# A transformer block with quadratic-feature attention and two experts: fewer changes between whole-array and tiled matmuls, widened sums by halves, lists laid anew

### What does this kernel compute?

```python
def reference(x, Wq, Wk, Wv, Wo, Wr, br, W1, b1, W2, b2):      # x: (32, 256, 128)
    q, k, v = heads(_layernorm(x) @ Wq), heads(_layernorm(x) @ Wk), heads(_layernorm(x) @ Wv)
    qf, kf = taylor_exp(q), taylor_exp(k)      # [1, x / d^(1/4), vec(x x^T) / (sqrt(2) sqrt(d))], d = 16
    A = jnp.tril(jnp.einsum('bhnf,bhmf->bhnm', qf, kf))
    y = jnp.einsum('bhnm,bhme->bhne', A, v)
    z = 1.0 / (jnp.einsum('bhlf,bhlf->bhl', qf, jnp.cumsum(kf, axis=2)) + EPS)
    x = x + (y * z[..., None]).transpose(0, 2, 1, 3).reshape(b, l, 1024) @ Wo
    n = _layernorm(x)
    _, idx = jax.lax.top_k(n[:, 0, :] @ Wr + br, 2)
    h = gelu(jnp.einsum('bsd,bkde->bkse', n, W1[idx]) + b1[idx][:, :, None, :])
    o = jnp.einsum('bkse,bkef->bksf', h, W2[idx]) + b2[idx][:, :, None, :]
    return x + jnp.sum(o, axis=1) / 2
```

### Which lines change?

TensorE's list keeps all its matmuls and changes their order: the second v block stands ahead of y2, the scores s3 ahead of the last v block, and the down projection ahead of y0, which is then followed by s0 of the next iteration. The widened sums go in two transfers by pairs of heads (pairs 0 to 3, pairs 4 to 7), each for both heads of a pair, in place of two transfers by head; each has its own semaphore and waits for the normalisations of its own pairs. The lists of SyncE, ScalarE and VectorE are laid in another order. The amount of work is the same.

```diff
-    ("s1", VAL), ("v0", VAL), ("y2", OUT), ("v1", VAL),
-    ("s2", VAL), ("up", EXP), ("y3", OUT), ("v2", VAL), ("v3", VAL),
-    ("s3", VAL), ("xT", NORM), ("wo", OUT), ("y0", SUM), ("down", EXP),
+    ("s1", VAL), ("v0", VAL), ("v1", VAL), ("y2", OUT),
+    ("s2", VAL), ("up", EXP), ("y3", OUT), ("v2", VAL),
+    ("s3", VAL), ("v3", VAL), ("xT", NORM), ("wo", OUT), ("down", EXP), ("y0", SUM),
...
 # SyncE
+                def widen(h):
+                    reach_apart(sp, z_out, times(16, b, 0), w_loaded["q"])
+                    reach_apart(sp, y_normed[2 * h + 1], b - 1, w_loaded["q"])
+                    pairs = slice(h * PAIRS // 2, (h + 1) * PAIRS // 2)
+                    sp.dma_start(z_wide[:, pairs, :].rearrange("p g n -> p (g n)"),
+                                 z_dram[:, pairs].rearrange("i g n -> i (g n)").unsqueeze(1)
+                                 .broadcast_to([2, DV, PAIRS // 2 * L])).then_inc(z_widened[h], 16)
...
-                if HEAD in it.parts and (not isinstance(b, int) or b + 3 < B):
-                    reach_apart(sp, xn_done, b + 2, w_loaded["q"])
-                    sp.dma_start(x_in[nxt][:, :, :], x_v[batch(b) + 3]).then_inc(x_loaded[nxt], 16)
                 if SUM in it.parts:
-                    reach_apart(sp, z_out, times(16, b, 0), w_loaded["q"])
-                    reach_apart(sp, y_normed[PAIRS // 2 - 1], b - 1, w_loaded["q"])
-                    for i in range(2):
-                        sp.dma_start(z_wide[i * DV:(i + 1) * DV, :, :],
-                                     z_dram[i].unsqueeze(0).broadcast_to([DV, PAIRS, L])).then_inc(z_widened, 16)
+                    widen(0)
+                if isinstance(b, int) and b == 0:
+                    load_rest()
+                if SUM in it.parts:
+                    widen(1)
...
 # ScalarE
-                if OUT in it.parts:
-                    high_y(1)
                 if VAL in it.parts:
                     copy_v(0)
+                if OUT in it.parts:
+                    high_y(1)
                 if it.attends:
                     square(3)
                     square(4)
+                    square(5)
+                if VAL in it.parts:
+                    copy_v(1)
+                if OUT in it.parts:
+                    high_y(2)
...
                 if it.attends:
                     square(6)
-                    square(7)
                 if NORM in it.parts:
...
                     nc.scalar.activation(xT_hi[par][:, :], ps("xT")[:, 0:L], ACT.Copy).then_inc(xT_hi_done, 1)
+                if it.attends:
+                    square(7)
                 if VAL in it.parts:
                     copy_v(3)
...
 # VectorE
-                    reach(dve, z_widened, times(32, b, -1))
+                    reach(dve, z_widened[g // 2], times(16, b, -1))
...
+                if it.attends:
+                    add_one(0)
                 if HEAD in it.parts:
                     low_part("q", 0)
...
-                if it.attends:
-                    add_one(0)
-                    add_one(1)
-                if OUT in it.parts:
-                    normalise(0)
...
+                if OUT in it.parts:
+                    normalise(0)
+                if it.attends:
+                    add_one(1)
...
+                if OUT in it.parts:
+                    low_y(0)
                 if it.attends:
                     add_keys(0)
                 if OUT in it.parts:
-                    low_y(0)
                     normalise(1)
```

More of the change, by code:

```diff
@@ L298, in block_kernel @@
         keys_added, rowsum_copied = sem("keys_added"), sem("rowsum_copied")
-        sums_loaded, denom_done, z_done, z_out, z_widened = (
-            sem(n) for n in ("sums_loaded", "denom_done", "z_done", "z_out", "z_widened"))
+        sums_loaded, denom_done, z_done, z_out = (sem(n) for n in ("sums_loaded", "denom_done", "z_done", "z_out"))
+        z_widened = [sem(f"z_widened{h}") for h in range(2)]
         y_normed = [sem(f"y_normed{g}") for g in range(PAIRS // 2)]
@@ L369, in run @@
                                      ).then_inc(sums_loaded, 16)
-                if isinstance(b, int) and b == 0:
-                    load_rest()
+                if HEAD in it.parts and (not isinstance(b, int) or b + 3 < B):
+                    reach_apart(sp, xn_done, b + 2, w_loaded["q"])
+                    sp.dma_start(x_in[nxt][:, :, :], x_v[batch(b) + 3]).then_inc(x_loaded[nxt], 16)
                 if HEAD in it.parts:
                     store_parts(b, 0, "q")
+                if isinstance(b, int) and b == 1:
+                    sp.dma_start(x_res[:, :, :], x_v[0]).then_inc(x_res_loaded, 16)
+                if HEAD in it.parts:
                     store_parts(b, 1, "k")
@@ L376, in run @@
                     stack(b, 0, "q", nxt)
-                if isinstance(b, int) and b == 1:
-                    sp.dma_start(x_res[:, :, :], x_v[0]).then_inc(x_res_loaded, 16)
                 if SUM in it.parts:
                     reach_apart(sp, z_done, b + 0, w_loaded["q"])
-                    reach_apart(sp, z_widened, times(32, b, -1), w_loaded["q"])
+                    for h in range(2):
+                        reach_apart(sp, z_widened[h], times(16, b, -1), w_loaded["q"])
                     sp.dma_start(z_dram.rearrange("i g (c n) -> (i g c) n", n=T * H), z[:, :]).then_inc(z_out, 16)
@@ L384, in run @@
                     stack(b, 1, "k", nxt)
-                if HEAD in it.parts and (not isinstance(b, int) or b + 3 < B):
-                    reach_apart(sp, xn_done, b + 2, w_loaded["q"])
-                    sp.dma_start(x_in[nxt][:, :, :], x_v[batch(b) + 3]).then_inc(x_loaded[nxt], 16)
                 if SUM in it.parts:
-                    reach_apart(sp, z_out, times(16, b, 0), w_loaded["q"])
-                    reach_apart(sp, y_normed[PAIRS // 2 - 1], b - 1, w_loaded["q"])
-                    for i in range(2):
-                        sp.dma_start(z_wide[i * DV:(i + 1) * DV, :, :],
-                                     z_dram[i].unsqueeze(0).broadcast_to([DV, PAIRS, L])).then_inc(z_widened, 16)
+                    widen(0)
[3 more added lines that the diff above has]
+                    widen(1)
+                if EXP in it.parts:
+                    reach_apart(sp, y_out_done, b - 2, w_loaded["q"])
+                    sp.dma_start(out_v[batch(b) - 3], y_out[:, :, :]).then_inc(stored, 16)
                 if OUT in it.parts and (not isinstance(b, int) or b - 1 < B):
@@ L396, in run @@
                     sp.dma_start(x_res[:, :, :], x_v[batch(b) - 1]).then_inc(x_res_loaded, 16)
-                if EXP in it.parts:
-                    reach_apart(sp, y_out_done, b - 2, w_loaded["q"])
-                    sp.dma_start(out_v[batch(b) - 3], y_out[:, :, :]).then_inc(stored, 16)
             iterations(sp, B, run)
@@ L515, in run @@
                     act.wait_ge(scales_done[0], 1)
-                if it.attends:
-                    square(0)
                 if isinstance(b, int) and b == 2:
@@ L521, in run @@
                     nc.scalar.activation(b2_flat, b2_flat, ACT.Copy, scale=1.0 / TOP).then_inc(b2_halved, 1)
+                if it.attends:
+                    square(0)
                 if HEAD in it.parts:
@@ L539, in run @@
                     square(2)
+                if VAL in it.parts:
+                    copy_v(0)
                 if OUT in it.parts:
                     high_y(1)
-                if VAL in it.parts:
-                    copy_v(0)
                 if it.attends:
@@ L553, in run @@
                     last.then_inc(gelu_done, 1)
-                if VAL in it.parts:
-                    copy_v(1)
                 if OUT in it.parts:
-                    high_y(2)
-                if it.attends:
-                    square(5)
+                    high_y(3)
                 if VAL in it.parts:
                     copy_v(2)
-                if OUT in it.parts:
-                    high_y(3)
                 if it.attends:
                     square(6)
-                    square(7)
                 if NORM in it.parts:
@@ L705, in run @@
                     maxima(0)
+                if b == -1:
+                    maxima(1)
+                if isinstance(b, int) and b == 0:
+                    maxima(2)
                 if EXP in it.parts:
@@ L708, in run @@
                     norm(x1, mv2, rstd2, rstd2_done, xn2, xn2_done, b - 2)
-                if b == -1:
-                    maxima(1)
+                if it.attends:
+                    add_one(0)
                 if HEAD in it.parts:
                     low_part("q", 0)
+                if b == -1:
+                    scale_weights(1)
                 if isinstance(b, int) and b == 0:
-                    maxima(2)
-                if it.attends:
-                    add_one(0)
-                    add_one(1)
+                    scale_weights(2)
                 if OUT in it.parts:
                     normalise(0)
```

(39 more changed lines are left out.)

### What did one profiled run look like?

The page is one execution under the profiler, slowest core; times in us unless marked ns, Lnnn a source line. Parts: engine busy times, 40 slices in busy tenths (PEclk is TensorE's granted clock), DMA queues, the critical chain, the costliest instruction groups (busy, mean ns, idle before and its releaser), DMA issues. The chain is left out here.

```text
span 701.6 us, 19833 instructions
## 1 busy us (share of the span) xinstructions
PE 644.5 (92%) x6473; PEld 406.3 (58%) x6473; DVE 592.0 (84%) x1481; ACT 448.2 (64%) x739; POOL 342.0 (49%) x588
## 2 busy tenths in 40 slices
PE   2576899999999999999999999999999999999874
PEld 1223556665666666665666666665666666665553
DVE  6577889989999999999888999999988899988742
ACT  1375577776667667776667667776667667776320
POOL 1143356555544555555644555555644555554311
PEclk9989999999999999999999999999999999999986
DMA  3735565555556655555556665555656665652330
GB/s 114 205 102 138 152 177 162 141 144 144 153 147 159 173 174 158 153 142 145 144 142 159 173 174 159 149 144 141 161 136 158 169 174 155 157 135 68 78 76 15
DMA packets 89391, 100.81 MB, mean 144 GB/s; under 512 B 16146, under 2 KB 76818, under 8 KB 85266
## 3 DMA queue, kind: packets, MB, share of 16 engines
q1 hardware_dynamic: 89362, 100.44, 53.8%
HBM read 78.39 MB, written 21.50 MB: 142 GB/s over the span
## 5 line engine op out<-in xcount | busy, mean ns | idle before, releaser
L432 POOL TENSOR_SCALAR_AFFINE_SELECT a_sb<-a_sb 128x512 f32<-128x512 f32 x256 | 203.6, 810 | 235.2 <-DVE a_sb L656 235.2
L489 ACT ACTIVATE a_sb<-ps_s,t_scale 128x768 f32<-128x768 f32 x256 | 228.0, 910 | 134.1 <-PE ps_s L849 134.1
L866 PE MATMUL ps_y<-a_sb,v_sb 128*64 128x256 f32 (+1 forms) x2048 | 197.5, 335 | 13.7 <-DVE y_sb L694 11.6
L866 PEld LDWEIGHTS ps_y<-a_sb,v_sb 128*64 128x64 f32 x2048 | 133.2, 138 | 77.8 <-issue 41.3
L656 DVE TENSOR_SCALAR a_sb<-a_sb 128x768 f32<-128x768 f32 x256 | 136.1, 560 | 6.3 <-ACT a_sb L489 6.1
L694 DVE TENSOR_TENSOR y_sb<-ps_y,z_wide 128x512 f32<-128x512 f32 x128 | 87.5, 683 | 21.7 <-PE ps_y L866 11.8
L701 DVE TENSOR_TENSOR y_lo<-y_sb,y_hi 128x512 f16<-128x512 f32 x128 | 88.1, 688 | 13.9 <-ACT y_hi L496 13.3
L496 ACT ACTIVATE y_hi<-y_sb 128x512 f16<-128x512 f32 x128 | 81.3, 635 | 26.1 <-DVE y_sb L694 26.1
L938 PE MATMUL ps_m<-wo_hi,y_hi 128*128 128x128 f16 x512 | 87.9, 219 | 2.1 <-DVE y_lo L701 1.9
L423 POOL TENSOR_TENSOR rstd<-var,minus_half 128x2 f32<-128x2 f32 x64 | 65.0, 1015 | 47.9 <-DVE var L680 47.9
L938 PE MATMUL ps_m<-wo_hi,y_lo 128*128 128x128 f16 x512 | 87.8, 219 | 0.0
(11 more groups left out here) (90 smaller groups left out, 1002.9 us busy)
## 6 DMA issues: line engine op xcount, KB each, us to landing
z_wide<-inverse_sums SPq DMA_DIRECT2D x64, 512.0 KB, 6.8
qk_parts<-qk_parts_sb SPq DMA_DIRECT2D x64, 256.0 KB, 2.3
q_stack<-qk_parts SPq DMA_DIRECT2D x64, 256.0 KB, 3.0
k_stack<-qk_parts SPq DMA_DIRECT2D x64, 256.0 KB, 3.0
x_in<-in_L_attn_hidden_states SPq DMA_DIRECT2D x32, 128.0 KB, 3.6
x_res<-in_L_attn_hidden_states SPq DMA_DIRECT2D x32, 128.0 KB, 4.7
out<-y_out SPq DMA_DIRECT2D x32, 128.0 KB, 2.4
w_sb<-in_L_ffn_W SPq DMA_DIRECT2D x2, 512.0 KB
```

The costliest lines, as they stand in the source:

```text
L432: pool.affine_select(out=blocks, in_=blocks, compare_op=ALU.is_ge, fill=0.0, base=0, pattern=[[0, 2], [0, 2], [1, P]], channel_multiplier= ...
L489: nc.scalar.activation(a_sb[par][:, p, :, P:P + HC], ps_s[p % 2][:, :, 0:HC], ACT.Square, bias=1.0, scale=t_scale[:, 0:1]).then_inc(square ...
L866: last = pe.matmul(ps_y[i * DV:(i + 1) * DV, p % 2, 0:cols[1] - cols[0]], v_sb[side][:, t, h * DV:(h + 1) * DV], a_sb[side][:, p, i, cols[ ...
```

### What were the times without the change?

| what | value |
|---|---|
| median of three runs | 702.47 us (701.31 to 709.06) |
| profiled execution, its time | 703.33 us |
| profiled execution, its span | 701.6 us |
| TensorE busy | 644.5 us (92%) |
| VectorE busy | 592.0 us (84%) |
| ScalarE busy | 448.2 us (64%) |
| GpSimd busy | 342.0 us (49%) |
| weighted values on TensorE, busy, 2048 matmuls | 197.5 us |
| widened sums, 64 transfers, issue to landing | 6.8 us |

### Faster or slower?

The edit cost 40.8% of the run time.

The changed kernel takes 991.23 us (median of 4 runs, 988.3 to 993.06) against 702.56 us before: a ratio of 1.408, with a 95% interval of 1.400 to 1.416. The forecast was 694 us.

The account below looks back on a forecast made before the run. TensorE was taken to bound the kernel where the change acts. 702.5 - 6.4 (array changes) - 4 (widened sums) + 2 (shortened distances), with the reordered beginning as zero, gave 694 us, between 687 and 703.

Parts of the forecast that it names:

- The step that failed: At y1: first half of the widened sums goes out early, so y1's wait of 0.87 us should disappear; 4 us taken.
- The way to a slower kernel that was named: VectorE or ScalarE misses a shortened distance by about 0.5 us every iteration: 712 us; slower by over 1% had 0.09.
- a shortened distance: y2 to y3 shorter by about 0.65 us, down projection without y0 as cushion, y0 closer to y1; 2 us allowed.
- The term for array changes: TensorE: six changes from whole-array to tiled matmuls an iteration in place of eight, 0.2 us times 32, 6.4 us gained.
- The term for the widened sums: Split by pairs, y1's wait behind VectorE and the z_wide transfer should disappear; 4 us gained over the whole span.

### Why was the prediction wrong?

The prediction was 694 us, between 687 and 703. The kernel took 991.23, because each transfer of the widened sums ran on two DMA engines of 16, at 53 GB/s. One step failed by far more than the rest together.

**The step that failed: "the first half need only outlast the second normalisation and goes out early, so this wait should disappear."** It says that the first of the two transfers by pairs of heads may start as soon as the second normalisation is done with the old sums, so that VectorE no longer waits for the new ones. It priced when the transfer starts, and took for granted that it would last no longer than before (6.8 us from issue to landing). It lasts much longer. The transfer before named 64 partitions in its slowest dimension. The new one covers 128 partitions, but its source counts 2 heads first, then 64 repeats, then 1024 numbers, and it runs on 2 of the core's 16 DMA engines. In the first microsecond in which all compute engines stood still the DMA share was 0.13 and the rate 53 GB/s, as in the six before it (0.12 to 0.13, 49 to 53 GB/s). At that rate a half of 512 KB takes 9.9 us (524,288 bytes / 53 GB/s) and the two halves 19.8 us, on the same two engines; in the trace VectorE used the first half 12.4 us and the second 22.5 us behind their issue. The iteration used to last 19.7 us (the mean distance from row sums to row sums between 150 and 350 us) and now lasts 28.6; 8.9 us in each of 32 iterations is 285 us. VectorE waited 276.7 us for the widened sums in place of 7.7, and TensorE 223.7 us for VectorE in place of 11.6. In the iteration followed, the wait ahead of y1, the second block of weighted values, also brought TensorE's granted clock down to 0.50, and its sixteen matmuls took 2.83 us in place of 1.52; from 100 to 900 us the granted clock was 0.86. Of 285.0 us of longer span, 207.1 are idle time of TensorE and 77.9 longer busy time.

The other half of the step, that the first transfer goes out early, did not come true either. Both transfers go out together, 2.65 us behind the store of the inverse sums that they read (394.63 to 397.28), where they went 2.5 us behind it before. Waiting for fewer normalisations moved nothing, as the last of them had ended 1.77 us ahead of the issue in the kernel before already (351.72 and 353.49).

That the two engines are the main cause is shown by three facts. With the same halves written as two transfers by head, and nothing else changed in the new kernel, it took 676.88 us, beside 700.86 for the kernel before. With the old lists and only the two-head transfer, it took 990.33 us. With the transfers by head and the 64 repeated rows of each counted as 2 times 32 it took 1020.59 us, counted as 4 times 16 it took 729.12 us, and the DMA shares were 0.12 to 0.13 and 0.25 to 0.27. The transfers of other data took longer as well, the output 18.3 us to land against 2.4, as is to be expected if their part on those two engines stands behind the sums; no run separates this from the longer issue on SyncE's queue (4.10 us for the output's store in the iteration followed, against 0.41).

The Trainium skill states a rule for this in "DMA: Bandwidth & Descriptors", section "Why a DMA increments its semaphore by 16 and not by 1": the number of engines is the largest one up to 16 that divides the slowest dimension, other than 1, of both sides. The shares of 0.13 for a count of two and 0.25 for a count of four agree with it here. Applied to the diff, it gives 16 for the old transfer (64 on both sides) and 2 for the new one (2 and 128), ahead of any run.

**The way to a slower kernel that was named was not the one that came.** The prediction gave 712 us for the case that an engine misses a shortened distance by half a microsecond in every iteration. With the new lists and the sums moved as two transfers by head for each half, the distances held: TensorE waited for the normalisations 3.1 us in the whole run. What is left of that fear is the way from y2 to y3, the last two blocks of weighted values, where the stretch of the up projection grew from 1.06 to 1.12 us.

**The term for array changes, 6.4 us (two changes fewer from whole-array to tiled matmuls in an iteration), was right in kind and a little small.** With the new lists the output projection and the down projection take 2.69 + 1.04 us from start to next start, where they took 2.78 + 1.09; the first two v blocks take 1.40 together, where they took twice 0.75. With 0.01 from the last two v blocks to the output projection (2.10 in place of 2.11) that is 0.25 us in an iteration, 8.0 us in 32. The new lists alone, with the transfers as before, took 687.38 us against 700.86. The rows, first of the kernel before, then with the new lists and the transfers by head:

```profile
335.23 0.22 PE L938 MATMUL ps_m<-wo_hi,y_lo 128*128 128x128 f16 x1
335.38 1.52 PE L866 MATMUL ps_y<-a_sb,v_sb 128*64 128x256 f32 x16
```

```profile
342.23 0.22 PE L950 MATMUL ps_m<-wo_hi,y_lo 128*128 128x128 f16 x1
342.28 1.11 PE L980 MATMUL ps_m<-w_sel,hT 128*128 128x128 f32 x8
343.32 1.52 PE L878 MATMUL ps_y<-a_sb,v_sb 128*64 128x256 f32 x16
```

The down projection now starts 0.05 us behind the last output matmul, about the distance of two matmuls of the output projection; the first block of weighted values, y0, used to start 0.15 behind it.

**The term for the widened sums, 4 us, was too small when the transfer is spread.** With the old lists and the sums in halves, each as two transfers by head, TensorE's wait fell from 11.6 to 2.2 us and the time by 8.3 us, to 692.54 (the interval gives 5 to 13). The halves left no earlier; each transfer landed after 5.0 us in place of 6.8. The forecast was scaled from the middle of the run, 100 to 640 us, which has 4.2 of the 11.6; the rest lies nearer the ends, where the stages fill and empty.

**One gain was not seen.** In most iterations before, y1 stood about 0.19 us without the profile showing an idle time, as the modelled end of the router's matmuls covers it. TensorE and then VectorE of the kernel before:

```profile
401.90 0.20 PE L952 MATMUL ps_m<-wr_sb,x2T 128*1 128x8 f32 x2
402.21 1.52 PE L866 MATMUL ps_y<-a_sb,v_sb 128*64 128x256 f32 x16
```

```profile
401.39 0.68 DVE L694 TENSOR_TENSOR y_sb<-ps_y,z_wide 128x512 f32<-128x512 f32 x1
```

y1 starts 0.31 us after the router, and 0.14 after the end of the normalisation that frees its PSUM tile (401.39 + 0.68 = 402.07). With the new lists, in which VectorE normalises ahead of one more addition, and with the transfers by head, it starts 0.12 us after the router, and the normalisation has ended 0.90 us ahead of it (347.39 + 0.68 = 348.07):

```profile
348.85 0.20 PE L964 MATMUL ps_m<-wr_sb,x2T 128*1 128x8 f32 x2
348.97 1.30 PE L878 MATMUL ps_y<-a_sb,v_sb 128*64 128x256 f32 x12
```

```profile
347.39 0.68 DVE L703 TENSOR_TENSOR y_sb<-ps_y,z_wide 128x512 f32<-128x512 f32 x1
```

0.19 us in 32 iterations is 6 us. With the old lists and halves by head the distance stayed at 0.31 in most iterations, so it is the list that brings it. The three gains, 8.3 + 8.0 + 6, less 2 for y3 (0.06 in 32), are 20.3 us of the 24.0 by which that kernel is faster than the kernel before (700.86 to 676.88). The rest, 3.7 us, is not explained; it is less than the scatter of the kernel before, 696.93 to 704.6.

### What carries over to other kernels?

When a diff rewrites a DMA, read both access patterns from their slowest dimension before pricing when it starts: a broadcast that puts a count of two outermost turned a transfer that landed in 6.8 us into one whose halves were used 12.4 and 22.5 us behind their issue, with the same bytes. The marks of it here were a low DMA share next to idle engines, close to a small number of sixteenths, and other transfers that landed late. Ask also which of several waits ahead of a transfer ends last: taking away one that had already ended moved no issue here. And look for waits between the starts of matmuls too, since modelled ends can cover some tenths of a microsecond in an iteration.

### What did the runs show of the hardware?

Two DMA engines moved 53 GB/s together here, and four 94 to 111 GB/s. A transfer's share of engines was set by how its source counts, not by the number of partitions that it fills: 128 partitions filled through two engines, and 64 partitions through two, four, or, with a count of 64, fast enough to land in 5.1 us.

After a gap of 5.75 us on TensorE the granted clock was 0.50, the 1.2 GHz level, when it started again, and at full level, 2.4 GHz, later in the same iteration; on the average of 100 to 900 us the changed kernel's clock was 0.86.
